# A recurrence's gate product in two halves, each half in a PSUM bank of its own

## The chip, the cores and the metric

The kernel runs on one core of one Trainium2 chip. The metric is the device time of one execution in microseconds; the time of the kernel before is the median of three runs, 2815.95 us (2813.88 to 2817.95). The rows come from one profiled execution of the same kernel. Times are in us unless marked ns. In the rows PE is TensorE's matmuls, PEld its weight loads, DVE is VectorE, ACT is ScalarE and POOL is GpSimd; a q behind the name stands for that engine's sequencer. L298 is line 298 of the kernel.

## What is computed

A block with a gated recurrence and a feed-forward part over x of 4 x 2048 x 256 float32. The part that the change touches is the recurrence:

```python
z = sigmoid(einsum('bld,ed->ble', x, Wg) + bg)
def step(h, inp):
    x_t, z_t = inp
    pred_x = h @ Wr.T + br
    error = x_t - pred_x
    h_new = decay_factor * h + one_minus * (z_t * error)
    return (h_new, h_new)
_, ys = jax.lax.scan(step, h0, (x_t_first, z_t_first))
```

After it come a layer norm, an output projection, the residual, and a feed-forward part: attention over 16 heads plus a mixture of 8 experts (the two best of each token). That part is most of the kernel's time and stays as it is.

## The kernel before

The order of the whole is: `normalise_and_gate` (layer norm and gate), `prepare_sweeps`, `sweep` (the recurrence), `look_at_defect`, a second `sweep` that runs only where the first has not settled (it does not run in the profile), `project_states`, and `feed_forward`.

The recurrence is long (2048 steps), so the kernel cuts each of the 4 sequences into 64 chunks of 32 steps. All 256 chunks run side by side as lanes, in two groups of 128 lanes (`GL`). A sweep takes all lanes through their 32 steps; then each chunk's start is set to the end of the chunk before it, and the next sweep begins. There are 4 sweeps (`SWEEPS`), hence 128 steps with two groups each.

The state lies transposed: 128 partitions hold one half of the 256 features, `m` = 0 or 1 says which half (`DH` = 2), and the columns are the 128 lanes of a group. With the gate's factor `gain` and the input's part `drive` made beforehand, a step of one group is

- TensorE, L320: `pred` = Wr times the state. For each output half `m` two products over the input halves `q` are added up in PSUM. In float32 the profile shows each as two matmuls, so 8 for a group in a step.
- ScalarE, L328: `kept` = decay factor times the state, one instruction for each half; L342 copies the state into the history.
- POOL, L352: `free` = `kept` + `drive`, one instruction for each half.
- VectorE, L298: `bent` = `pred` times `gain`, one instruction for both halves. L305: the new state = `free` - `bent`, one instruction for both halves.

Each engine has its own program, a loop over sweeps and a loop over steps, and within a step it takes group 0 and then group 1. The order is fixed by hand. What is late is settled by semaphores: `state_ready` releases TensorE and ScalarE, `kept_ready` releases POOL (half by half), `pred_ready` the product L298, and `free_ready` and `stored` the state L305; `own` is VectorE's semaphore for its own earlier result (the state waits for the product). The thresholds grow with the sweep n and the step t, so each engine computes them in registers as it goes (the sequencer's FUSED_REGOPS and ALU_OP). `TURN` counts how often `own` is raised in a step.

The two halves of a group's `pred` lie in one PSUM bank, `pred[:, g, 0:256]`, and `pred_ready` is raised by the last matmul of the group.

Of the kernel before, what the change touches and what calls it, by code (L numbers as in the profile page):

```python
# [9 lines left out]
ALU = mybir.AluOpType  # L10
# [3 lines left out]
P = 128  # L14
B, L, D = 4, 2048, 256
DH = D // P
# [11 lines left out]
GL = LANES // 2  # L28
# [210 lines left out]
def lanes_of(ap, g):  # L239

    return ap[:, g, :, :].rearrange("p m (b c) -> p m b c", c=CHUNKS)
# [11 lines left out]
def sweep(nc, k, name, count, when=always, first=0):  # L253

    state, start = k["state"], k["start"]
    hist = k["xy"][:].rearrange("p t d -> p (t d)").rearrange("p (m t) -> p m t", m=DH)  # L260
    drive, gain = k["drive"], k["gain"]
    at_step = lambda a, g, t: a[:, :, bass.ds((t + first) * LANES + g * GL, GL)]
    S = STEPS - first
    with ExitStack() as ctx:
        sem = lambda n: ctx.enter_context(nc.semaphore(f"{name}_{n}"))
        sb = lambda n, shape, dt=F32: ctx.enter_context(nc.sbuf_tensor(f"{name}_{n}", shape, dt))
        ps = lambda n, shape, dt=F32: ctx.enter_context(nc.psum_tensor(f"{name}_{n}", shape, dt))
        kept = sb("kept", [P, 2, DH, GL])
        free = sb("free", [P, 2, DH, GL])
        bent = sb("bent", [P, 2, DH, GL])  # L270
        pred = ps("pred", [P, 2, 512])
        own = sem("own")
        state_ready = [sem(f"state_ready{g}") for g in range(2)]
        kept_ready = [sem(f"kept_ready{g}") for g in range(2)]
        free_ready = [sem(f"free_ready{g}") for g in range(2)]
        pred_ready = [sem(f"pred_ready{g}") for g in range(2)]
        stored = [sem(f"stored{g}") for g in range(2)]
        block = ctx.enter_context(nc.Block())
        TURN = 2

        @block.vector
        def _(vec):
            with when(vec), vec.Fori(0, count) as n:
                mine = Steps(own, n * (4 + TURN * S))

                for g in range(2):
                    for m in range(DH):
                        mine.add(nc.vector.tensor_copy(lanes_of(start, g)[:, m, :, 1:CHUNKS],
                                                       lanes_of(state, g)[:, m, :, 0:CHUNKS - 1]))
                mine.wait(vec)  # L290
                for g in range(2):
                    nc.vector.tensor_copy(state[:, g, :, :], start[:, g, :, :]).then_inc(state_ready[g], 1)
                with vec.Fori(0, S) as t:
                    turn = Steps(own, n * (4 + TURN * S) + 4 + t * TURN)
                    for g in range(2):

                        vec.wait_ge(pred_ready[g], n * S + t + 1)
                        turn.add(nc.vector.tensor_tensor(bent[:, g, :, :], pred[:, g, 0:DH * GL].rearrange("p (m c) -> p m c", m=DH),  # L298
                                                         at_step(gain, g, t), ALU.mult))
                        turn.wait(vec)  # L300

                        vec.wait_ge(free_ready[g], n * S + t + 1)

                        vec.wait_ge(stored[g], n * S + t + 1)
                        nc.vector.tensor_tensor(state[:, g, :, :], free[:, g, :, :], bent[:, g, :, :],  # L305
                                                ALU.subtract).then_inc(state_ready[g], 1)
                for g in range(2):
                    vec.wait_ge(state_ready[g], (n + 1) * (S + 1))
                    vec.wait_ge(stored[g], (n + 1) * S + 1)

        @block.tensor
        def _(pe):
            with when(pe), pe.Fori(0, count) as n:
                with pe.Fori(0, S) as t:
                    for g in range(2):

                        pe.wait_ge(state_ready[g], n * (S + 1) + t + 1)
                        for m in range(DH):
                            for q in range(DH):
                                ins = nc.tensor.matmul(pred[:, g, m * GL:(m + 1) * GL], k["wr"][:, q, m * P:(m + 1) * P],  # L320
                                                       state[:, g, q, :], start=(q == 0), stop=(q == DH - 1))
                        ins.then_inc(pred_ready[g], 1)

        @block.scalar
        def _(act):
            def keep_state(g):
                for m in range(DH):
                    nc.scalar.activation(kept[:, g, m, :], state[:, g, m, :], ACT.Copy,  # L328
                                         scale=k["keep"][:, m:m + 1]).then_inc(kept_ready[g], 1)

            for g in range(2):
                act.sem_inc(stored[g], 1)
            with when(act), act.Fori(0, count) as n:
                for g in range(2):
                    act.wait_ge(state_ready[g], n * (S + 1) + 1)
                    keep_state(g)
                with act.Fori(0, S) as t:
                    for g in range(2):

                        act.wait_ge(state_ready[g], n * (S + 1) + t + 2)  # L340
                        keep_state(g)
                        nc.scalar.copy(at_step(hist, g, t), state[:, g, :, :]).then_inc(stored[g], 1)  # L342

        @block.gpsimd
        def _(pool):
            with when(pool), pool.Fori(0, count) as n:
                with pool.Fori(0, S) as t:
                    for g in range(2):
                        for m in range(DH):

                            pool.wait_ge(kept_ready[g], (n * (S + 1) + t) * DH + m + 1)
                            ins = nc.gpsimd.tensor_tensor(free[:, g, m, :], kept[:, g, m, :], at_step(drive, g, t)[:, m, :], ALU.add)  # L352
                        ins.then_inc(free_ready[g], 1)
# [954 lines left out]
def build(nc, io):  # L1308
    with ExitStack() as ctx:
# [8 lines left out]
        with ExitStack() as scan:  # L1318
            sb2 = lambda name, shape, dt=F32: scan.enter_context(nc.sbuf_tensor(name, shape, dt))
            k["xy"] = sb2("xy", [P, TILES, D])  # L1320
            inner = scan.enter_context(ExitStack())
            sb2 = lambda name, shape, dt=F32: inner.enter_context(nc.sbuf_tensor(name, shape, dt))
            k["gain"] = sb2("gain", [P, DH, T])
            k["drive"] = sb2("drive", [P, DH, T])
            gate, k["of_gate"] = ExitStack(), []
            normalise_and_gate(nc, k, gate)
            k["state"] = sb2("state", [P, 2, DH, GL])
            k["start"] = sb2("start", [P, 2, DH, GL])
            k["ones"] = sb2("ones", [P, P])
            k["wr"] = sb2("wr", [P, DH, D])  # L1330
            k["agree"] = sb2("agree", [1, 1], I32)
            k["wr_in"] = inner.enter_context(nc.semaphore("wr_in"))
            prepare_sweeps(nc, k)
            gate.close()
            sweep(nc, k, "sweep", SWEEPS)
            look_at_defect(nc, k)

            sweep(nc, k, "rest", CHUNKS, unless(k["agree"]))
            inner.close()
            project_states(nc, k)  # L1340
# [42 lines left out]
```

## Time and profile before

| | |
|---|---|
| median of three runs | 2815.95 us (2813.88 to 2817.95) |
| the profiled execution | 2821.58 us, its span 2819.7 us |
| busy in the span | PE 94%, PEld 46%, DVE 41%, ACT 84%, POOL 12% |
| mean granted TensorE clock | 0.979 |

The busy shares are means over stages with different limits: most of the span is the feed-forward part, where PE and ACT are busy nearly all the time. The recurrence lies between 108 and 426 us. The profile is read for that stretch alone: in the windows, each engine's busy time in it; in the timeline, the start and the length of each instruction and, in brackets, how long the engine was idle before it and whose signal ended that.

### The profile page before, as it was taken

The numbers are of one execution on the slowest core, as the hardware profiler recorded it, in microseconds if no ns is written. First come the engines' busy times: TensorE is split into PE (matmuls) and PEld (weight loads), VectorE is DVE, ScalarE is ACT, GpSimd is POOL, SyncE is SP. The second block draws the span as 40 slices with busy tenths as digits, with TensorE's granted clock in tenths as the row PEclk, the third lists the DMA queues.
The fourth block names the chain that finished last, engine by engine and source line by source line (L and its number), as shares of the span: only waits on it lengthen the run. The fifth ranks groups of instructions, "written<-read, shape, count | busy, mean of one in ns | idle before, by whom it ended". The sixth has DMA issues, their size and how long they took to land.

```text
span 2819.7 us, 49364 instructions
## 1 busy us (share of the span) xinstructions
PE 2660.0 (94%) x17696; PEld 1307.5 (46%) x17696; DVE 1151.4 (41%) x2432; ACT 2374.8 (84%) x3212; POOL 327.9 (12%) x564
## 2 busy tenths in 40 slices
PE   5888896799999999999999999999999999999999
PEld 3577785553333334534333345333333453433333
DVE  7577778663222223632222236222222362232222
ACT  5677784279999997699999986999999869999998
POOL 0377782400000000000000001000000010000000
PEclk9999998899999999999999999999999999999999
DMA  3000003680404001904040018140400081404000
GB/s 124 4 0 0 0 0 104 237 193 11 58 1 72 1 12 50 224 15 58 1 73 1 8 46 226 20 58 1 73 1 8 31 238 22 58 1 58 1 9 23
DMA packets 78296, 149.55 MB, mean 53 GB/s; under 512 B 9816, under 2 KB 39768, under 8 KB 73368
## 3 DMA queue, kind: packets, MB, share of 16 engines
q1 hardware_dynamic: 78104, 146.96, 23.2%
q8 instruction: 125, 2.05, 0.3%
q14 instruction: 67, 0.55, 0.1%
HBM read 95.35 MB, written 51.45 MB: 52 GB/s over the span
## 4 chain that ended last, share of the span: by engine, by line
PE 76%; DVE 3%; ACT 1%; issue 1%; DVEq 0%
PE att_pv_ps L1065 34%; PE att_s_ps L1054 23%; PE att_x_ps L1086 14%; PE pr_q_ps L780 2%; PE att_x_ps L1074 1%; PE pr_v_ps L789 1%; DVE pr_piece L895 1%; PE pr_xT_ps L761 0%; DVE pr_peaks L897 0%; ACT att_probs L1130 0%; ACT pr_piece L823 0%; DVE xt L849 0%; PE pr_xT_ps L776 0%; ACT xt L805 0%; PE att_pv_ps L1091 0%
## 5 line engine op out<-in xcount | busy, mean ns | idle before, releaser
L1130 ACT ACTIVATE att_probs<-att_s_ps 128x1024 f32<-128x1024 f32 x2048 | 1937.8, 1029 | 124.3 <-PE att_s_ps L1054 109.1
L1065 PE MATMUL att_pv_ps<-att_probs,values 128*17 128x512 f32 x8192 | 985.2, 599 | 0.0
L1054 PE MATMUL att_s_ps<-qst,kst 50*128 50x512 f32 x4096 | 727.6, 442 | 2.5 <-ACT att_probs L1130 1.1
L1168 DVE TENSOR_TENSOR att_biased<-att_x_ps,att_bpair 128x512 f32<-128x512 f32 x256 | 177.1, 692 | 1124.5 <-PE att_x_ps L1086 1124.5
L1054 PEld LDWEIGHTS att_s_ps<-qst,kst 50*128 50x128 f32 x4096 | 330.3, 186 | 610.7 <-ACT att_probs L1130 531.2
L1086 PE MATMUL att_x_ps<-att_wp,xt 128*128 128x512 f32 x1536 | 425.0, 412 | 0.0
L1065 PEld LDWEIGHTS att_pv_ps<-att_probs,values 128*17 128x17 f32 x8192 | 187.6, 96 | 493.6 <-issue 326.2
L1086 PEld LDWEIGHTS att_x_ps<-att_wp,xt 128*128 128x128 f32 x1536 | 268.5, 188 | 130.7 <-issue 84.4
L320 PE MATMUL sweep_pred<-state,wr 128*128 128x128 f32 x2048 | 270.3, 287 | 53.6 <-DVE state L305 34.0
L320 PEld LDWEIGHTS sweep_pred<-state,wr 128*128 128x128 f32 x2048 | 246.3, 196 | 78.2 <-DVE state L305 57.4
L352 POOL TENSOR_TENSOR sweep_free<-sweep_kept,drive 128x128 f32<-128x128 f32 x512 | 251.5, 515 | 172.6 <-ACT sweep_kept L328 170.2
L1171 DVE SCALAR_TENSOR_TENSOR acc<-att_biased,share,acc 128x256 f32<-128x256 f32 x512 | 248.3, 485 | 18.2
L328 ACT ACTIVATE sweep_kept<-state,keep 128x128 f32<-128x128 f32 x528 | 182.6, 393 | 76.9 <-DVE state L305 65.7
L1213 POOL TENSOR_SCALAR pr_xn<-acc,mean,rstd 128x256 f32<-128x256 f32 x32 | 38.6, 1227 | 1698.6 <-DMA acc<-x 1698.6
L298 DVE TENSOR_TENSOR sweep_bent<-sweep_pred,gain 128x256 f32<-128x256 f32 x256 | 108.7, 425 | 72.1 <-PE sweep_pred L320 71.0
L305 DVE TENSOR_TENSOR state<-sweep_free,sweep_bent 128x256 f32<-128x256 f32 x256 | 121.0, 473 | 8.8
L1148 DVE COPY att_mixed<-att_pv_ps 128x512 f32<-128x512 f32 x64 | 44.3, 692 | 180.5 <-PE att_pv_ps L1065 179.9
L780 PE MATMUL pr_q_ps<-xt,wq 128*128 128x512 f32 x384 | 104.0, 416 | 13.8 <-DVE xt L849 8.2
L823 ACT ACTIVATE pr_piece<-pr_q_ps,vec 128x512 fp32r<-128x512 f32 x64 | 44.3, 692 | 75.3 <-PE pr_q_ps L780 72.6
L342 ACT COPY xy<-state 128x256 f32 x256 | 99.4, 388 | 0.0
L780 PEld LDWEIGHTS pr_q_ps<-xt,wq 128*128 128x128 f32 x384 | 71.7, 196 | 37.5 <-DVE pr_piece L895 14.5
L1154 DVE RECIPROCAL att_inv<-att_x_ps 128x16 f32<-128x16 f32 x64 | 16.5, 258 | 128.5 <-PE att_x_ps L1074 128.5
(139 smaller groups left out, 1138.5 us busy)
## 6 DMA issues: line engine op xcount, KB each, us to landing
pieces<-pr_piece SPq DMA_DIRECT2D x64, 512.0 KB, 4.3
qst<-pieces SPq DMA_DIRECT2D x72, 256.0 KB
kst<-pieces SPq DMA_DIRECT2D x72, 256.0 KB
xy<-in_x SPq DMA_DIRECT2D x16, 512.0 KB, 7.6
proj_x<-in_x SPq DMA_DIRECT2D x16, 512.0 KB, 4.7
x<-proj_x SPq DMA_DIRECT2D x16, 512.0 KB, 2.9
acc<-x SPq DMA_DIRECT2D x16, 512.0 KB, 5.8
att_wpair<-in_wexp SPq DMA_DIRECT2D x16, 512.0 KB, 25.4
```

The source lines that it names most:

```text
L298: turn.add(nc.vector.tensor_tensor(bent[:, g, :, :], pred[:, g, 0:DH * GL].rearrange("p (m c) -> p m c", m=DH), at_step(gain, g, t), ALU.m ...
L305: nc.vector.tensor_tensor(state[:, g, :, :], free[:, g, :, :], bent[:, g, :, :], ALU.subtract).then_inc(state_ready[g], 1)
L320: ins = nc.tensor.matmul(pred[:, g, m * GL:(m + 1) * GL], k["wr"][:, q, m * P:(m + 1) * P], state[:, g, q, :], start=(q == 0), stop=(q == ...
L328: nc.scalar.activation(kept[:, g, m, :], state[:, g, m, :], ACT.Copy, scale=k["keep"][:, m:m + 1]).then_inc(kept_ready[g], 1)
L352: ins = nc.gpsimd.tensor_tensor(free[:, g, m, :], kept[:, g, m, :], at_step(drive, g, t)[:, m, :], ALU.add)
L780: ins = nc.tensor.matmul(q_ps[:, n % 2, :], wq[:, w_part, q, o * P:(o + 1) * P], xt[:, x_part, q, g * SPAN:(g + 1) * SPAN], start=(y == 0) ...
L1054: ins = nc.tensor.matmul(s_ps[:, u % BANKS, h, :], kst[rows, g % 2, pair, kt * P:(kt + 1) * P], qst[rows, g % 2, pair, it * SPAN:(it + 1) ...
L1065: ins = nc.tensor.matmul(pv_ps[32 * h:32 * h + VC, :], values[:, kt, g * GH + h, :], probs[:, (2 * key + h // 2) % SLOTS_OF_PROBS, h % 2, ...
L1086: ins = nc.tensor.matmul(x_ps[:], xt[:, x_part, q, at], wp[:, g % 2, w_part, q, :], start=(i == 0), stop=(i == len(PIECES) - 1))
L1130: nc.scalar.activation(probs[:, u % SLOTS_OF_PROBS, :, :], s_ps[:, u % BANKS, :, :], ACT.Exp, scale=HD ** -0.5).then_inc(a["exp_done"].sem, 1)
L1168: nc.vector.tensor_tensor(biased[:], x_ps[:], bpair[:, g % 2, :], ALU.add).then_inc(a["x_taken"].sem, 1)
L1171: mine.add(nc.vector.scalar_tensor_tensor(out=at, in0=biased[:, e * D:(e + 1) * D], scalar=share[:, t, 2 * g + e:2 * g + e + 1], in1=at, o ...
```

## The change

`pred` gets a bank for each half of each group. The last matmul of each half raises `pred_ready`, so it counts twice as fast. VectorE waits for each half and multiplies it by itself; the state still waits for both. `TURN` follows the number of products.

```diff
-        pred = ps("pred", [P, 2, 512])
+        pred = ps("pred", [P, 2, DH, 512])
...
-        TURN = 2
+        TURN = 2 * DH
...
-                        vec.wait_ge(pred_ready[g], n * S + t + 1)
-                        turn.add(nc.vector.tensor_tensor(bent[:, g, :, :], pred[:, g, 0:DH * GL].rearrange("p (m c) -> p m c", m=DH),
-                                                         at_step(gain, g, t), ALU.mult))
+                        for m in range(DH):
+                            vec.wait_ge(pred_ready[g], (n * S + t) * DH + m + 1)
+                            turn.add(nc.vector.tensor_tensor(bent[:, g, m, :], pred[:, g, m, 0:GL], at_step(gain, g, t)[:, m, :], ALU.mult))
...
                         for m in range(DH):
                             for q in range(DH):
-                                ins = nc.tensor.matmul(pred[:, g, m * GL:(m + 1) * GL], k["wr"][:, q, m * P:(m + 1) * P],
+                                ins = nc.tensor.matmul(pred[:, g, m, 0:GL], k["wr"][:, q, m * P:(m + 1) * P],
                                                        state[:, g, q, :], start=(q == 0), stop=(q == DH - 1))
-                        ins.then_inc(pred_ready[g], 1)
+                            ins.then_inc(pred_ready[g], 1)
```

## Rows read from the trace of the kernel before

**Rows 1.** The page: span, and two groups of instructions (busy us, mean ns | idle before).

```profile
span 2819.7 us, 49364 instructions
...
L1168 DVE TENSOR_TENSOR att_biased<-att_x_ps,att_bpair 128x512 f32<-128x512 f32 x256 | 177.1, 692 | 1124.5 <-PE att_x_ps L1086 1124.5
...
L298 DVE TENSOR_TENSOR sweep_bent<-sweep_pred,gain 128x256 f32<-128x256 f32 x256 | 108.7, 425 | 72.1 <-PE sweep_pred L320 71.0
```

**Rows 2.** Windows of the sweeps: length; busy PE, PEld, DVE, ACT, POOL; clock.

```profile
108.60:187.60 79.00, 67.66 (x512) 61.56 (x512) 58.71 (x130) 61.05 (x193) 65.12 (x128) 0.98 0.00 0
190.10:268.60 78.50, 67.62 (x512) 61.52 (x512) 58.63 (x130) 60.91 (x193) 65.12 (x128) 0.98 0.00 0
271.20:347.50 76.30, 67.02 (x512) 61.11 (x512) 55.51 (x130) 61.49 (x196) 60.70 (x128) 0.98 0.00 0
350.00:425.90 75.90, 67.05 (x510) 61.14 (x509) 54.88 (x128) 60.41 (x194) 60.22 (x128) 0.97 0.00 0
```

**Rows 3.** Timeline of DVE: state of group 0, third and last step, sweeps 2, 3.

```profile
197.85 0.42 DVE L305 TENSOR_TENSOR state<-sweep_free,sweep_bent 128x256 f32<-128x256 f32 x1
...
267.19 0.42 DVE L305 TENSOR_TENSOR state<-sweep_free,sweep_bent 128x256 f32<-128x256 f32 x1
...
279.08 0.44 DVE L305 TENSOR_TENSOR state<-sweep_free,sweep_bent 128x256 f32<-128x256 f32 x1
...
345.19 0.47 DVE L305 TENSOR_TENSOR state<-sweep_free,sweep_bent 128x256 f32<-128x256 f32 x1
```

**Rows 4.** Timeline of DVE, one step of sweep 3 (start, length, instruction, [idle before]).

```profile
301.88 0.45 DVE L305 TENSOR_TENSOR state<-sweep_free,sweep_bent 128x256 f32<-128x256 f32 x1
302.31 0.42 DVE L298 TENSOR_TENSOR sweep_bent<-sweep_pred,gain 128x256 f32<-128x256 f32 x1
...
303.68 0.42 DVE L298 TENSOR_TENSOR sweep_bent<-sweep_pred,gain 128x256 f32<-128x256 f32 x1 [0.49 <-PE sweep_pred L320]
304.14 0.48 DVE L305 TENSOR_TENSOR state<-sweep_free,sweep_bent 128x256 f32<-128x256 f32 x1
```

**Rows 5.** Timeline of ACT and POOL in the same step, one instruction a row.

```profile
302.36 0.40 ACT L328 ACTIVATE sweep_kept<-state,keep 128x128 f32<-128x128 f32 x1 [0.39 <-DVE state L305]
...
303.01 0.50 POOL L352 TENSOR_TENSOR sweep_free<-sweep_kept,drive 128x128 f32<-128x128 f32 x1 [0.38 <-ACT sweep_kept L328]
303.47 0.45 POOL L352 TENSOR_TENSOR sweep_free<-sweep_kept,drive 128x128 f32<-128x128 f32 x1
303.88 0.45 POOL L352 TENSOR_TENSOR sweep_free<-sweep_kept,drive 128x128 f32<-128x128 f32 x1
```

**Rows 6.** Timeline of DVE, one step of sweep 2.

```profile
244.61 0.60 DVE L305 TENSOR_TENSOR state<-sweep_free,sweep_bent 128x256 f32<-128x256 f32 x1
245.19 0.43 DVE L298 TENSOR_TENSOR sweep_bent<-sweep_pred,gain 128x256 f32<-128x256 f32 x1
245.65 0.42 DVE L305 TENSOR_TENSOR state<-sweep_free,sweep_bent 128x256 f32<-128x256 f32 x1
246.57 0.42 DVE L298 TENSOR_TENSOR sweep_bent<-sweep_pred,gain 128x256 f32<-128x256 f32 x1 [0.49 <-PE sweep_pred L320]
247.03 0.55 DVE L305 TENSOR_TENSOR state<-sweep_free,sweep_bent 128x256 f32<-128x256 f32 x1
```

**Rows 7.** Timeline of POOL in the same step, one instruction a row.

```profile
245.82 0.56 POOL L352 TENSOR_TENSOR sweep_free<-sweep_kept,drive 128x128 f32<-128x128 f32 x1 [0.30 <-ACT sweep_kept L328]
246.35 0.45 POOL L352 TENSOR_TENSOR sweep_free<-sweep_kept,drive 128x128 f32<-128x128 f32 x1
246.84 0.45 POOL L352 TENSOR_TENSOR sweep_free<-sweep_kept,drive 128x128 f32<-128x128 f32 x1
```

**Rows 8.** One line's instructions: L401 (ns min/median/max, first and last start).

```profile
L401 DVE TENSOR_TENSOR defect_gap<-state,start x4: 284/284/291, 428.0 to 428.6; 128x126 f32<-128x126 f32 x4
```

**Rows 9.** Timeline of DVE after the sweeps: the same four, merged.

```profile
427.98 0.89 DVE L401 TENSOR_TENSOR defect_gap<-state,start 128x126 f32<-128x126 f32 x4
```

**Rows 10.** One line's instructions: the sequencer's at L298, which carry the wait.

```profile
L298 DVEq FUSED_REGOPS  x256: 57/57/77, 111.0 to 424.0; - x128
```

## The prediction

> **What bounds it now.** I read the page first, then the four sweeps as windows, then the VectorE timeline of single steps, and last the ScalarE and POOL instructions of the same steps. The page [rows 1] shows the cut piece: 256 products `bent` of 425 ns, before which VectorE sat idle for 71.0 us because TensorE had not delivered; that idle time is what the change aims at. The windows [rows 2] show that the recurrence is 79.0 + 78.5 + 76.3 + 75.9 = 309.7 us of the 2819.7 us span; the diff touches nothing else, so 2510 us stand. No engine fills these windows: TensorE is busy for 67 to 68 us of each, POOL for 60 to 65, ScalarE for 60 to 61, VectorE for 55 to 59. So a step is bound by a circle of waits, not by one engine's work, and the circle must be found.
>
> The states of group 0 give the length of a step [rows 3]: in sweep 2 (267.19 - 197.85)/29 = 2.39 us, in sweep 3 (345.19 - 279.08)/29 = 2.28 us. The same instructions run at two paces; by the lengths in the windows, sweep 1 goes with sweep 2, sweep 4 with sweep 3. I call them the slow and the fast rhythm.
>
> **The circle of the fast rhythm.** State 0 (group 0's update) ends at 301.88 + 0.45 = 302.33 [rows 4]. ScalarE starts `kept` at 302.36, it takes 0.40; POOL starts its first addition at 303.01 (0.25 later), which takes 0.50; the second starts at 303.47, the third (the first of group 1) at 303.88 and ends at 304.33 [rows 5]. Meanwhile the product of group 0, released by TensorE, ran from 303.68 to 304.10, and state 0 started at 304.14, but it took 0.48 instead of the 0.42 that it takes undisturbed [rows 6]: it ended at 304.62, 0.29 after POOL's instruction. The reader is to see that a state and a POOL addition never run side by side: whichever started second ends about 0.3 after the first, 0.29 for a state behind POOL [rows 4, 5], 0.31 for POOL behind a state (state 0 ends at 245.65 + 0.42 = 246.07, the addition begun at 245.82 ends at 246.38 [rows 6, 7]). The product, which has one input in PSUM, runs beside POOL at its 0.42.
>
> The Trainium skill (SBUF — State Buffer, section Who interferes with whom) states this as a lock: a VectorE instruction with two SBUF inputs and a GpSimd instruction that reads SBUF share a read interface, and the second to issue is fully blocked until the first finishes. The trace agrees on the order; a whole 0.42 behind the blocker, as the rule might be read, would end state 0 at 304.75, and the row says 304.62.
>
> So the fast circle is 0.03 + 0.40 + 0.25 + 0.50 - 0.04 + 0.45 - 0.04 + 0.45 + 0.29 = 2.29: state 0, ScalarE, three POOL additions, the port, state 0. Neither TensorE nor a product is in it.
>
> **The change, part by part.**
> *The halves themselves.* A VectorE product with a PSUM input takes 692 ns for 512 columns and 425 for 256 [rows 1]: 1.04 ns a column, so 128 columns take 425 - 133 = 292 ns. The trace has no two such halves in a row. Nearest are four independent 128x126 VectorE instructions of 284 ns [rows 8] that together take 0.89 [rows 9]: (0.89 - 0.28)/3 = 0.20 from start to start, so the next one starts about 0.08 before the last ends. A pair thus takes 0.20 + 0.29 = 0.49 where one instruction took 0.42: plus 0.07 where both halves are ready, minus 0.13 where only the second is waited for. Bounds of the spacing: 0.20 from that row, 0.29 if the halves do not overlap at all.
>
> The Trainium skill (VectorE: DVE Perf Modes, section The DRAIN you can't avoid) speaks against the split: the next operation cannot start until the pipe is empty, though it adds that one which is not held starts earlier. By the first sentence a pair would take 0.58; the row of the four says 0.49.
>
> *The new wait.* Each half has a wait of its own, carried by a register instruction of 57 ns on VectorE's sequencer [rows 10]. It runs beside the half before it, which covers 0.20. If that cover is too short (further register work for the new thresholds), the spacing grows towards the upper bound above. Behind this wait VectorE holds the second half and the state, and for the state wait TensorE and ScalarE; they wait for the second half of the matmuls already today.
>
> *TensorE.* The same 8 matmuls of 4 pairs in the same order, one more signal per group, two more banks: nothing. First matmul and last product are as before, so the second half's data come when the whole came before.
>
> *Group 0, fast rhythm.* The first half falls into the 0.49 us that VectorE is idle ahead of 303.68 [rows 4]. The second starts at 303.68, as the whole does now, and ends at 303.97; state 0 asks at 304.01 instead of 304.14. POOL's third addition has started at 303.88, by 0.13 earlier. The state waits behind it and ends at 304.62, as now. The 0.13 turn into a longer state (0.61 instead of 0.48).
>
> *Group 1, fast rhythm.* Its product starts at 302.31, at the end of state 0 [rows 4]: VectorE, not TensorE, is late. The halves may start 0.08 before the state's end and take 0.49: the same end within 0.01. Together: 2.29 in every step against a mean of 2.28, so +0.01 on 62 steps (31 intervals in each of two sweeps) = +0.6 us.
>
> *Slow rhythm.* Here state 1 is the one behind POOL: the product of group 1 ends at 246.99, state 1 starts at 247.03, POOL's addition began at 246.84 and ends at 247.29, state 1 ends at 247.58 [rows 6, 7]. With halves it asks at 246.57 + 0.29 + 0.03 = 246.89, still 0.05 behind POOL. The gain is lost again. And the product of group 0 (245.19) is not waiting for TensorE: a pair moves state 0 by +0.07, and the addition that is behind it (245.82) with it. Written as a circle from the end of state 1: product of group 0 0.02 to 0.08 before it, 0.20 + 0.29 + 0.03 + 0.42 to the end of state 0, 0.31 to the end of the addition, then -0.03 + 0.45, 0.04 + 0.45, and 0.29: 2.45 less 0.02 to 0.08, 2.37 to 2.43. Before: 2.39. I take 2.39, since the start is set by the loop's turn of registers, which may come either way: 0 us, bounds 62 x (-0.02 to +0.04) = -1.2 to +2.5.
>
> *Sum*: +0.6 us. The profiled execution took 2821.58 us, 5.6 above the median 2815.95 of the three runs; the sum is a difference, so I put it on the median: 2816.5. One sweep that changes rhythm moves the time by 31 x 0.11 = 3.4 us, about the 4.07 us between the lowest and the highest of the three runs.
>
> **The rivals.**
> *Slower: VectorE becomes the circle.* Place: between the two halves. If the second half starts 0.29 after the first (no overlap, or register work of that length), every pair costs 0.09 more. In the fast rhythm state 1 then ends 0.09 later, and the first addition, already held by it (0.50 instead of 0.45), with it; in the slow rhythm state 0 does. 62 + 62 + a few steps at sweep starts, 126 x 0.09 = +11 us: 2828. It decides from a spacing of 0.25 on (0.045 x 126 = 5.6 us). For it: a semaphore wait stands between the halves, which the four instructions did not have. Against: 57 ns of register work has 200 to hide in. Chance 0.20. It is also what the Trainium skill's sentence on the empty pipe (VectorE: DVE Perf Modes, section The DRAIN you can't avoid) would make of the pair.
>
> *Faster: the states get the port first.* Then the 0.13 survive in every step: 126 x 0.13 = -16 us, 2799.5. For: the margin in the slow rhythm is 0.05. Against: 0.13 in the fast one, and POOL's start hangs on ScalarE and POOL alone. Chance 0.06.
>
> *Faster: all sweeps fall into the fast rhythm*, since the first steps of a sweep are timed anew: 62 x 0.11 = -6.8 us, 2809. For: two of four do it already. Against: the circle of the slow rhythm stays closed. Chance 0.10.
>
> *Forecast*: both circles hold, 0.62, its own range 2812 to 2822 (the bounds above and one sweep's rhythm either way). 0.02 for the rest.
>
> **How the numbers follow.** A difference of 0.2%, 5.6 us, is about what can be told from none. Faster by more: the two faster cases less the part of the second that falls short, 0.13. Slower by more: the slower case and a tail of the forecast, 0.21. The rest 0.66. The range takes in the fast-rhythm case and the slower case, 2809 to 2828, and leaves out the 2799.5 and little else.
>
> **What would show it.** Right: 512 products of about 292 ns; the states no shorter but longer in the fast rhythm, state 0 near 0.6; POOL's additions as long as before; steps of 2.28 to 2.30 or 2.37 to 2.43. Wrong: second halves that start over 0.25 behind the first where both are ready (the slower rival); states back at 0.42 and POOL's additions longer (the port's order turned); steps under 2.25.

## The result: five microseconds faster, and not by the halves alone

The changed kernel takes 2812.32 us, median of 20 runs (2808.81 to 2814.98). The kernel before took 2817.3 us beside it, also 20 runs (2812.17 to 2819.77). The ratio is 0.9983, 95% interval 0.9977 to 0.9990: 5.0 us or 0.17% less. The forecast was 2816.5, no difference; the time lies inside the range, near its lower end. What happened looks like what the prediction had as its rival "all sweeps fall into the fast rhythm", with 1 chance in 10.

The first view of the profile after is its page. The groups answer to [rows 1]; columns are busy us, mean ns, idle before with its releaser.

```profile
span 2809.7 us, 50132 instructions
...
L352 POOL TENSOR_TENSOR sweep_free<-sweep_kept,drive 128x128 f32<-128x128 f32 x512 | 243.6, 505 | 171.2 <-ACT sweep_kept L328 171.2
...
L299 DVE TENSOR_TENSOR sweep_bent<-sweep_pred,gain 128x128 f32<-128x128 f32 x512 | 135.6, 284 | 32.8 <-issue 19.5
L305 DVE TENSOR_TENSOR state<-sweep_free,sweep_bent 128x256 f32<-128x256 f32 x256 | 112.7, 440 | 29.0 <-DVE sweep_bent L299 24.5
```

Of the 32.8 us that VectorE is idle ahead of the products, 19.5 are "issue", time in which it waited for nothing that the profile shows. For TensorE it waits here (us, times):

```profile
  PE sweep_pred L320: 7.3, 11
```

Before it was 71.0 us, so the change removed nearly all of the wait it aimed at. The time followed by 5. New on the page are 29.0 us of idle time ahead of the states, which do not wait for another engine but for the product just before them.

The windows of the sweeps (length; busy PE, PEld, DVE, ACT, POOL; clock) answer to [rows 2]:

```profile
109.40:184.80 75.40, 65.94 (x506) 59.98 (x504) 59.21 (x191) 60.31 (x192) 59.60 (x126) 0.98 0.00 0
186.60:261.20 74.60, 64.89 (x508) 58.79 (x506) 59.13 (x192) 60.67 (x194) 60.85 (x128) 1.00 0.00 0
263.70:339.40 75.70, 65.96 (x507) 59.81 (x505) 59.53 (x192) 60.38 (x192) 60.24 (x127) 0.99 0.00 0
341.80:417.30 75.50, 66.00 (x506) 59.90 (x505) 59.37 (x191) 60.28 (x192) 60.12 (x127) 0.98 0.00 0
```

Before, two windows were near 79 and two near 76; now all four are between 74.6 and 75.7. The states of group 0 in the VectorE timeline, third and last step of sweeps 2 and 4, answer to [rows 3]:

```profile
192.18 0.45 DVE L305 TENSOR_TENSOR state<-sweep_free,sweep_bent 128x256 f32<-128x256 f32 x1 [0.19 <-DVE sweep_bent L299]
...
258.40 0.44 DVE L305 TENSOR_TENSOR state<-sweep_free,sweep_bent 128x256 f32<-128x256 f32 x1 [0.19 <-DVE sweep_bent L299]
...
348.27 0.44 DVE L305 TENSOR_TENSOR state<-sweep_free,sweep_bent 128x256 f32<-128x256 f32 x1 [0.19 <-DVE sweep_bent L299]
...
414.48 0.44 DVE L305 TENSOR_TENSOR state<-sweep_free,sweep_bent 128x256 f32<-128x256 f32 x1 [0.19 <-DVE sweep_bent L299]
```

(258.40 - 192.18)/29 = 2.283 and (414.48 - 348.27)/29 = 2.283 us: the fast rhythm's own pace. Sweep 1 has it too; sweep 3 has 2.293, as its first steps are slow (more of this under the counts). The pace is no quicker than the quicker one of before, but no sweep stays in the slow rhythm. One step of sweep 2, in the VectorE timeline, answers to [rows 4]:

```profile
230.17 0.63 DVE L299 TENSOR_TENSOR sweep_bent<-sweep_pred,gain 128x128 f32<-128x128 f32 x2 [0.16 <-issue]
231.00 0.44 DVE L305 TENSOR_TENSOR state<-sweep_free,sweep_bent 128x256 f32<-128x256 f32 x1 [0.19 <-DVE sweep_bent L299]
231.36 0.47 DVE L299 TENSOR_TENSOR sweep_bent<-sweep_pred,gain 128x128 f32<-128x128 f32 x2
231.87 0.42 DVE L305 TENSOR_TENSOR state<-sweep_free,sweep_bent 128x256 f32<-128x256 f32 x1
```

and POOL's second, third and fourth addition of that step to [rows 5]:

```profile
230.29 0.45 POOL L352 TENSOR_TENSOR sweep_free<-sweep_kept,drive 128x128 f32<-128x128 f32 x1
230.71 0.45 POOL L352 TENSOR_TENSOR sweep_free<-sweep_kept,drive 128x128 f32<-128x128 f32 x1
231.12 0.63 POOL L352 TENSOR_TENSOR sweep_free<-sweep_kept,drive 128x128 f32<-128x128 f32 x1
```

State 0 ends at 231.44, 0.28 after POOL's third addition (231.16), as before. But it does not get there by asking early and waiting. The pair ends at 230.80, and the state starts only at 231.00: 0.20 (0.19 in the row), where [rows 4] have 0.04, from 303.68 + 0.42 = 304.10 to 304.14. What fills the gap is a register instruction on VectorE's sequencer that was not there before (one line's instructions, ns min/median/max):

```profile
L302 DVEq ALU_OP  x128: 40/40/40, 110.1 to 414.3; - x128
```

It is at the wait for `free_ready`, once a step (128 times), ahead of state 0 alone. Before, this wait's threshold `n * S + t + 1` was the same number as that of `pred_ready`, and nothing stood at L302. In the changed kernel `pred_ready` counts twice as fast, the numbers differ, and the program computes one more. It takes 40 ns itself; the state starts 0.16 later for it. In the trace one can see why: before, the waits for `free_ready` and `stored` are passed while the product runs, and the state itself waits for the product. Now the register instruction carries the wait for the product, so it starts 0.04 after the pair's end, and the waits for `stored` and `free_ready` come behind it.

### The profile page after: what moved, and what is told of

Its sections match the earlier page's. It is cut to its first block, busy times and chain, and to the rows that moved or that the text cites. A ratio compares the mean times of both kernels' runs of the same rounds, so it can differ in the third digit from the quotient of the medians.

```text
span 2809.7 us, 50132 instructions
## 1 busy us (share of the span) xinstructions
PE 2660.3 (95%) x17696; PEld 1305.6 (46%) x17696; DVE 1162.7 (41%) x2688; ACT 2373.8 (84%) x3212; POOL 319.9 (11%) x564
## 4 chain that ended last, share of the span: by engine, by line
PE 77%; DVE 3%; ACT 1%; issue 1%; DVEq 0%
PE att_pv_ps L1065 34%; PE att_s_ps L1054 23%; PE att_x_ps L1086 14%; PE pr_q_ps L780 2%; PE att_x_ps L1074 1%; PE pr_v_ps L789 1%; DVE pr_piece L895 1%; PE pr_xT_ps L761 0%; DVE pr_peaks L897 0%; ACT att_probs L1130 0%; ACT pr_piece L823 0%; DVE xt L849 0%; PE pr_xT_ps L776 0%; ACT xt L805 0%; PE att_pv_ps L1091 0%
## 5 line engine op out<-in xcount | busy, mean ns | idle before, releaser
L352 POOL TENSOR_TENSOR sweep_free<-sweep_kept,drive 128x128 f32<-128x128 f32 x512 | 243.6, 505 | 171.2 <-ACT sweep_kept L328 171.2
L299 DVE TENSOR_TENSOR sweep_bent<-sweep_pred,gain 128x128 f32<-128x128 f32 x512 | 135.6, 284 | 32.8 <-issue 19.5
L305 DVE TENSOR_TENSOR state<-sweep_free,sweep_bent 128x256 f32<-128x256 f32 x256 | 112.7, 440 | 29.0 <-DVE sweep_bent L299 24.5
```

The source lines that it names most:

```text
L299: turn.add(nc.vector.tensor_tensor(bent[:, g, m, :], pred[:, g, m, 0:GL], at_step(gain, g, t)[:, m, :], ALU.mult))
```

## The experiments

Two things were thus changed, the halves and a register instruction. The first four kernels take them apart, all beside the same 24 runs of the kernel before (2814.05 us).

**The register instruction alone.** The kernel before, with POOL raising `free_ready` once per addition, so that its threshold differs from the others as it does in the changed kernel:

```diff
-                        vec.wait_ge(free_ready[g], n * S + t + 1)
+                        vec.wait_ge(free_ready[g], (n * S + t) * DH + DH)
...
-                        ins.then_inc(free_ready[g], 1)
+                            ins.then_inc(free_ready[g], 1)
```

> The kernel before, with free_ready raised by each half of POOL's addition, so that its threshold needs a register of its own: only the register operation that the change brings between the product and the state, no halves. Port order (the change won because state 0 asks for the port about 0.16 us later where TensorE is not waited for, and loses nothing where it is): here nothing comes earlier, so in the fast rhythm state 0 asks at 304.14 + 0.16 = 304.30, behind the start of POOL's fourth addition (304.29), and two additions of 0.41 go ahead of it: clearly slower, +15 to +50 us. Early halves (the gain is the first half's earlier delivery): no gain is left and the operation costs at most 0.16 x 126 = +20 us, state 0 still behind one addition. No effect of the register operation: 0 us.

2856.98 us, ratio 1.0144 (1.0126 to 1.0163): 43 us slower, 2.67 us a step in all four sweeps. The register instruction is a FUSED_REGOPS of 53 ns here, and the state starts 0.21 after the product. VectorE timeline of one step, and below it POOL's third and fourth addition:

```profile
231.10 0.42 DVE L298 TENSOR_TENSOR sweep_bent<-sweep_pred,gain 128x256 f32<-128x256 f32 x1 [0.56 <-PE sweep_pred L320]
231.73 0.68 DVE L305 TENSOR_TENSOR state<-sweep_free,sweep_bent 128x256 f32<-128x256 f32 x1 [0.21 <-DVE sweep_bent L298]
```

```profile
231.26 0.46 POOL L352 TENSOR_TENSOR sweep_free<-sweep_kept,drive 128x128 f32<-128x128 f32 x1
...
231.67 0.46 POOL L352 TENSOR_TENSOR sweep_free<-sweep_kept,drive 128x128 f32<-128x128 f32 x1
```

The state is ready to start 0.06 after POOL's fourth addition (231.67), so it lets two additions pass instead of one and ends 0.28 after the fourth (232.13 to 232.41). A delay of 0.16 costs a whole addition: 2.67 - 2.28 = 0.39 a step against the fast rhythm and 0.28 against the slow one, over 62 steps of each in the profiled execution 62 x 0.39 + 62 x 0.28 = 42 us. The time lies where the order at the port had put it. The port turns a small delay into a large one, or into nothing: the state of the fast rhythm waits 0.48 - 0.42 = 0.06 behind POOL [rows 4, 6], so a delay under that is free, and one of 0.16 is not.

**The halves alone.** The changed kernel, with `free_ready` raised per addition and `stored` counted by two, so that all thresholds are one number again and no instruction stands at L302:

```diff
-                        vec.wait_ge(free_ready[g], n * S + t + 1)
+                        vec.wait_ge(free_ready[g], (n * S + t) * DH + DH)
...
-                        vec.wait_ge(stored[g], n * S + t + 1)
+                        vec.wait_ge(stored[g], (n * S + t) * DH + DH)
```

> The changed kernel with free_ready and stored counted in the same steps as pred_ready, so that the extra register operation ahead of state 0 goes; halves and banks stay. Port order: without the delay state 0 can again ask ahead of POOL's third addition, the slow rhythm is back in some sweeps (2.34 to 2.40 us a step, others 2.28), and the time goes back to within 2 us of the kernel before, +3 to +5 us against the changed one. Early halves: at least as fast as the changed kernel, -5 us against before, and up to 0.16 x 126 = 20 us faster than it.

2811.72 us, ratio 0.9992 (0.9983 to 1.0001): no difference that can be told. Three sweeps run at 2.283, one at 2.388. A step of each rhythm on VectorE:

```profile
229.66 0.63 DVE L299 TENSOR_TENSOR sweep_bent<-sweep_pred,gain 128x128 f32<-128x128 f32 x2 [0.17 <-issue]
230.33 0.60 DVE L305 TENSOR_TENSOR state<-sweep_free,sweep_bent 128x256 f32<-128x256 f32 x1
...
300.21 0.42 DVE L305 TENSOR_TENSOR state<-sweep_free,sweep_bent 128x256 f32<-128x256 f32 x1
...
301.11 0.29 DVE L299 TENSOR_TENSOR sweep_bent<-sweep_pred,gain 128x128 f32<-128x128 f32 x1 [0.15 <-PE sweep_pred L320]
301.45 0.68 DVE L305 TENSOR_TENSOR state<-sweep_free,sweep_bent 128x256 f32<-128x256 f32 x1
```

and the POOL additions that stand ahead of the first and the third of these states, with the one behind the second:

```profile
230.19 0.46 POOL L352 TENSOR_TENSOR sweep_free<-sweep_kept,drive 128x128 f32<-128x128 f32 x1
...
300.36 0.59 POOL L352 TENSOR_TENSOR sweep_free<-sweep_kept,drive 128x128 f32<-128x128 f32 x1 [0.29 <-ACT sweep_kept L328]
...
301.40 0.45 POOL L352 TENSOR_TENSOR sweep_free<-sweep_kept,drive 128x128 f32<-128x128 f32 x1
```

This is the kernel that the prediction described. In the fast rhythm state 0 asks at 230.33, 0.14 after POOL's third addition, and takes 0.60: the 0.13 of the halves went into a longer state. In the slow one state 1 asks 0.05 behind POOL's addition and takes 0.68. The gains are lost at the port, and the slow rhythm still exists.

**The banks alone**, with one product that reads both halves:

```diff
-        pred = ps("pred", [P, 2, 512])
+        pred = ps("pred", [P, 2, DH, 512])
...
-pred[:, g, 0:DH * GL].rearrange("p (m c) -> p m c", m=DH)
+pred[:, g, :, 0:GL]
```

> The kernel before with each half of pred in a bank of its own, one product that reads both banks and one signal: the banks alone. Port order and early halves alike: no change, within 1.5 us of before, both rhythms present (2.39 and 2.28 us a step). Banks as the cause: -5 us.

2813.94 us, ratio 0.9998 (0.9989 to 1.0007), steps of 2.28 and 2.39: banks cost and bring nothing.

**Halves with one signal**: both halves wait for the whole product.

```diff
+                        vec.wait_ge(pred_ready[g], n * S + t + 1)
                         for m in range(DH):
-                            vec.wait_ge(pred_ready[g], (n * S + t) * DH + m + 1)
...
-                            ins.then_inc(pred_ready[g], 1)
+                        ins.then_inc(pred_ready[g], 1)
```

> The changed kernel with one signal for the whole product and a wait for it ahead of the two halves: the pair of instructions without early delivery and without the extra register operation. Port order: state 0 is later by the pair's 0.07 in both rhythms, which is less than the 0.15 to the next addition; fast steps 2.30 to 2.32, slow ones 2.40 to 2.42 where they occur; 0 to +5 us against before. Early halves: the gain is gone and the pair costs 0.07 to 0.09 in both groups where it is on the path, +9 to +11 us.

2823.73 us, ratio 1.0030 (1.0018 to 1.0042): 9.7 us more. Two sweeps run at 2.32 a step, two at 2.45. The first is as the port order had it, the second was too low there by 0.03 to 0.05, and the time lies outside its 0 to +5 and inside the rival's +9 to +11. So this run does not speak for the port order; it shows that splitting without the earlier first half costs.

**The port taken away.** If the port swallows what the halves give, a state that does not read `bent` from SBUF should show the gain. The next four kernels write the product back into its PSUM bank, and the state reads it there, so that only one of its inputs is in SBUF. (The kernel before, beside them: 2815.9 us, 16 runs.) The edit, shortened, here for the kernel before:

```diff
-                        turn.add(nc.vector.tensor_tensor(bent[:, g, :, :], pred...
+                        turn.add(nc.vector.tensor_tensor(pred[:, g, 0:DH * GL]..., pred...
...
-free[:, g, :, :], bent[:, g, :, :],
+free[:, g, :, :], pred[:, g, 0:DH * GL]...,
```

> The kernel before with the product written back into its PSUM bank instead of SBUF, so that the state has one SBUF input only; no halves. Port order: the state no longer meets POOL at the port; states 0.42, POOL additions 0.45 everywhere, one rhythm. A step is then a group's own circle, 1.36 from a state's end to its product, 0.42 product, 0.03, 0.42 state: 2.23 us in every sweep, -5 us against four fast sweeps and about -12 against a mixture: -6 to -13 us. If the port is not the cause: 0 us, both rhythms.

> The changed kernel with the product in PSUM, the extra register operation ahead of state 0 still there. Port order: group 0's circle is 1.36 + 0.29 + 0.19 + 0.42 = 2.26 us, group 1's is shorter and follows: 2.26 a step, -4 to -10 us against before, no better than the whole product in PSUM. If the register operation costs nothing by itself: 2.10 us a step, about -28 us.

> The product in PSUM, the halves, and no extra register operation (thresholds in step). Port order: both groups' circles are 1.36 + 0.29 + 0.03 + 0.42 = 2.10 us: the 0.13 that the halves deliver earlier is left in every step: 2.10 to 2.15 a step, -22 to -30 us against before, the fastest of all. Rival (VectorE is the next bound: two pairs and two states in a row, and the loop's turn of 0.58 from state 1 to the next product): 0.20 + 0.29 + 0.03 + 0.34 + 0.20 + 0.29 + 0.03 + 0.58 = 1.96 us, below it, so it should not show; if it does, 2.2 us a step, -15 us.

> The register operation alone (as in the first experiment) with the product in PSUM, no halves. Port order: its cost without the port is its own length, 0.16 to 0.20 us a step on group 0's circle: 2.39 to 2.43 a step, +20 to +25 us against the whole product in PSUM, half of what it costs beside the port (0.28 to 0.39 a step). If its cost beside the port was its own length: the same +41 us.

| kernel | us | ratio (95%) |
|---|---|---|
| whole product in PSUM | 2806.26 | 0.9970 (0.9958 to 0.9982) |
| the same with the register instruction | 2827.22 | 1.0044 (1.0030 to 1.0057) |
| halves in PSUM with the register instruction | 2808.55 | 0.9978 (0.9969 to 0.9987) |
| halves in PSUM without it | 2791.30 | 0.9913 (0.9898 to 0.9928) |

All four times lie in the ranges expected by the port order. With the steps of the traces, group 0's states over 29 intervals, the two causes and the port make one table, in us a step:

| | no register instruction | with it |
|---|---|---|
| whole product, port shared | 2.28 or 2.39 (before) | 2.67 |
| halves, port shared | 2.28 or 2.39 | 2.28 (the change) |
| whole product in PSUM | 2.25 | 2.42 |
| halves in PSUM | 2.11 | 2.27 |

Off the port the causes add up: the halves give 0.14 or 0.15, near the 0.13 of the prediction, and the register instruction takes 0.16 or 0.17, in every sweep alike. Beside the port they do not: alone, the halves are worth nothing and the instruction costs up to 0.39, and together they cost nothing in the fast rhythm. The page of the whole product in PSUM has POOL at 455 ns and the state at 421, both undisturbed:

```profile
L352 POOL TENSOR_TENSOR sweep_free<-sweep_kept,drive 128x128 f32<-128x128 f32 x512 | 220.6, 455 | 190.2 <-ACT sweep_kept L328 190.2
...
L305 DVE TENSOR_TENSOR state<-sweep_free,sweep_pred 128x256 f32<-128x256 f32 x256 | 107.7, 421 | 8.9
```

Halves in PSUM without the register instruction are the best version of this study, 24.6 us under the kernel before. State 0, third and last step of its first sweep, (178.35 - 117.07)/29 = 2.113:

```profile
117.07 0.42 DVE L305 TENSOR_TENSOR state<-sweep_free,sweep_pred 128x256 f32<-128x256 f32 x1
...
178.35 0.42 DVE L305 TENSOR_TENSOR state<-sweep_free,sweep_pred 128x256 f32<-128x256 f32 x1
```

**What chooses the rhythm.** The theory now: a sweep keeps the order that its first steps put VectorE and POOL in, and with the register instruction the slow order cannot hold, so the changed kernel must come back to 2.28 even if it is pushed out. Three kernels push every sweep in step 8, by a fill of 512 columns on VectorE (0.49 us) ahead of group 1's product; that is work the kernel does not have. A fourth has no push but puts a plain delay in the place of the register instruction (an 80-column copy ahead of state 0, in the halves alone). The kernel before, beside these four: 2813.65 us, 22 runs. The push, shortened:

```diff
+                        if late and g:
+                            nc.vector.memset(idle[:], 0.0)
...
-                with vec.Fori(0, S) as t:
+                with vec.Fori(0, 8) as t: step(t)
+                step(8, True)
+                with vec.Fori(9, S) as t: step(t)
```

> The kernel before, with a memset of 0.49 us on VectorE ahead of group 1's product in step 8 of each sweep (the loop is run as steps 0 to 7, step 8 written out, steps 9 to 31). In the fast rhythm it delays group 1 by about 0.4 us once; in the slow one it falls into VectorE's idle time. Port order: state 0 of the next step then asks ahead of POOL's third addition and the sweep goes on in the slow rhythm: steps 9 to 31 at 2.39 us in all four sweeps, +3 to +8 us against before. Rhythm fixed by the first steps alone: the delay is made up within a few steps, some sweeps at 2.28.

2820.63 us, ratio 1.0028 (1.0017 to 1.0038). Sweeps 1 and 3 are slow from their start, at 2.38; sweeps 2 and 4 run at 2.28 up to the push. From there to the end, 23 steps, all four run at 2.35, not the 2.39 expected: the order, once changed, stays.

> The changed kernel with the same push. Port order: state 0 always asks behind the start of POOL's third addition, so the slow rhythm cannot hold: steps at 2.28 us again soon after step 8 in all four sweeps, -2 to -6 us against before. If the changed kernel only happens to start its sweeps in the fast rhythm: pushed into the slow one like the kernel before, 2.38 to 2.41 us a step, 0 to +4 us.

2833.80 us, ratio 1.0076 (1.0062 to 1.0090). **Neither expectation held.** The sweeps run at 2.28 ahead of step 8 (the first after two slow steps), and do not come back: they go on at 2.52, 20 us slower in all. VectorE timeline, 43 us behind a push, and POOL's addition of the same moment:

```profile
257.20 0.68 DVE L308 TENSOR_TENSOR state<-sweep_free,sweep_bent 128x256 f32<-128x256 f32 x1 [0.18 <-POOL sweep_free L360]
257.81 0.47 DVE L302 TENSOR_TENSOR sweep_bent<-sweep_pred,gain 128x128 f32<-128x128 f32 x2
258.48 0.43 DVE L308 TENSOR_TENSOR state<-sweep_free,sweep_bent 128x256 f32<-128x256 f32 x1 [0.19 <-DVE sweep_bent L302]
...
259.72 0.68 DVE L308 TENSOR_TENSOR state<-sweep_free,sweep_bent 128x256 f32<-128x256 f32 x1 [0.18 <-POOL sweep_free L360]
```

```profile
258.50 0.72 POOL L360 TENSOR_TENSOR sweep_free<-sweep_kept,drive 128x128 f32<-128x128 f32 x1 [0.30 <-ACT sweep_kept L336]
```

State 0 still starts ahead of POOL's addition, by 0.02 (258.48 against 258.50), where it does so by 0.17 in the kernel before [rows 6, 7] and by 0.15 in the halves alone (300.21 against 300.36). With this lead the slow order can hold, and with the register instruction inside its circle a step is 2.52 where the pushed kernel before has 2.35.

But the push brings a second difference: steps 9 to 31 are a loop of their own, L313, and its turn is shorter than that of steps 0 to 7, L310. The turn's register instruction on VectorE's sequencer takes 70 ns instead of 160; in the changed kernel itself it takes 160 (ns min/median/max):

```profile
L310 DVEq FUSED_REGOPS  x32: 160/160/179, 106.6 to 377.1; - x32
...
L313 DVEq FUSED_REGOPS  x92: 70/70/77, 130.4 to 437.4; - x92
```

With it goes a larger lead of state 0: in the pushed halves alone, the next run, it grows from 0.15 to 0.18 behind the push, in sweeps that are slow from their start. So this run does not say what the slow order does in the changed kernel's own loop. That has to be read, and counted, in sweeps that nothing has pushed.

> The halves without the extra register operation, with the push of step 8. Port order: the push takes sweeps into the slow rhythm where they stay, 2.39 us a step in most of the four sweeps, +1 to +7 us against before. If the halves themselves keep the fast rhythm: 2.28 in all sweeps, like the changed kernel.

2820.84 us, ratio 1.0025 (1.0015 to 1.0035). The halves alone behave like the kernel before: two sweeps slow from the start at 2.39, two at 2.28 up to the push, all at 2.36 behind it.

The plain delay, in the halves alone:

```diff
+                        if g == 0:
+                            turn.add(nc.vector.tensor_copy(idle[:], pred[:, g, 0, 0:80]))
                         turn.wait(vec)
```

> The halves without the extra register operation, but with a copy of 80 PSUM columns on VectorE between the pair and state 0, on which the state waits: state 0 starts about 0.19 us after the pair by other means. Port order: as the changed kernel, no slow sweep, 2.28 to 2.29 us a step, -3 to -6 us against before. If the register operation helps in another way than by its delay: as the halves without it, slow sweeps among them.

2811.46 us, ratio 0.9994 (0.9985 to 1.0003). Half a miss: three sweeps at 2.28, but one at 2.53 in the profiled run, the longest of its eleven (2807.66 to 2821.05).

**Counting sweeps.** Four of the kernels, with 28 sweeps more work (one run each, so steps are read from the trace, not times compared):

```diff
-SWEEPS = 4
+SWEEPS = 32
```

> The kernel before with 32 sweeps instead of 4 (each begins anew, the result has settled after the fourth): how many of 32 sweeps fall into the slow rhythm. Rarer entrance (the change makes the slow rhythm rarer, it can still hold): 10 to 20 of 32 slow, at 2.39 us a step. Chance alone: the same share as in the changed kernel.

> The changed kernel with 32 sweeps. Rarer entrance: 0 to 4 of 32 slow, these at 2.52 us a step. Chance alone (none of its 8 unpushed sweeps was slow by luck): 10 or more of 32 slow.

> The halves without the extra register operation, with 32 sweeps. If that operation is what keeps sweeps out of the slow rhythm: 8 to 20 of 32 slow, at 2.36 to 2.39 us a step. If the halves are: 0 to 4 of 32.

> The halves with the copy of 80 columns ahead of state 0 in place of the register operation, with 32 sweeps. If the delay of state 0 is what does it: 0 to 8 of 32 slow, at 2.53 us a step. If it is something else in the register operation: 8 to 20 of 32 slow.

Slow sweeps: 1 of 32 in the kernel before (5004.38 us), 0 in the changed one (4997.18), 1 in the halves alone (5010.85), 4 in those with the plain delay (5026.61), at 2.53. A miss for the first and third, where many were expected: in so regular a row of sweeps one starts like the other, so 32 are hardly more evidence than a few. So two kernels had an empty loop ahead of each sweep, two turns longer each time:

```diff
+                with vec.Fori(0, n * 2 + 1):
+                    pass
                 mine.wait(vec)
```

> The halves without the extra register operation, 32 sweeps, and ahead of each sweep an empty loop on VectorE whose length grows by two turns from sweep to sweep, so that no sweep starts like the one before it. If the register operation is what keeps sweeps out of the slow rhythm: 8 to 20 of 32 slow, at 2.39 us a step. If the halves keep them out: 0 to 3 of 32.

> The changed kernel with the same growing pauses ahead of its 32 sweeps. If the register operation keeps sweeps out of the slow rhythm: 0 to 4 of 32 slow, at 2.52 us a step, the others 2.28. If it does not: about as many as without it, 8 or more.

The halves alone have 10 slow sweeps of 32 (5301.87 us), the changed kernel none (5278.61). State 0, third and last step of the tenth sweep, in the halves alone and then in the changed kernel:

```profile
852.17 0.42 DVE L307 TENSOR_TENSOR state<-sweep_free,sweep_bent 128x256 f32<-128x256 f32 x1
...
921.45 0.42 DVE L307 TENSOR_TENSOR state<-sweep_free,sweep_bent 128x256 f32<-128x256 f32 x1
```

```profile
843.14 0.44 DVE L307 TENSOR_TENSOR state<-sweep_free,sweep_bent 128x256 f32<-128x256 f32 x1 [0.19 <-DVE sweep_bent L301]
...
909.35 0.45 DVE L307 TENSOR_TENSOR state<-sweep_free,sweep_bent 128x256 f32<-128x256 f32 x1 [0.19 <-DVE sweep_bent L301]
```

69.28/29 = 2.389 against 66.21/29 = 2.283; the mark of the register instruction, 0.19 ahead of the state, is in the second only. Over all profiles, sweeps that nothing had pushed yet: 14 slow of 72 in the halves alone, 0 of 72 in the changed kernel.

**How a sweep leaves the slow order.** These counts are of whole sweeps; the first steps say more. The slow order, in which state 1 and not state 0 waits for POOL, stands in the first two steps of 14 of the 72 sweeps in the halves alone, and all 14 keep it, up to the push or the end. In the changed kernel it stands there in 14 of 72 as well, and all 14 lose it, 12 in the third step and 2 in the fifth. Sweep 3 of the changed kernel's own profile is one of them. States on VectorE, the second of them of group 1, and POOL's additions, several to a row:

```profile
267.63 0.42 DVE L305 TENSOR_TENSOR state<-sweep_free,sweep_bent 128x256 f32<-128x256 f32 x1 [0.19 <-DVE sweep_bent L299]
...
268.88 0.68 DVE L305 TENSOR_TENSOR state<-sweep_free,sweep_bent 128x256 f32<-128x256 f32 x1 [0.18 <-POOL sweep_free L352]
...
270.18 0.73 DVE L305 TENSOR_TENSOR state<-sweep_free,sweep_bent 128x256 f32<-128x256 f32 x1 [0.19 <-DVE sweep_bent L299]
...
272.75 0.44 DVE L305 TENSOR_TENSOR state<-sweep_free,sweep_bent 128x256 f32<-128x256 f32 x1 [0.19 <-DVE sweep_bent L299]
```

```profile
267.65 2.22 POOL L352 TENSOR_TENSOR sweep_free<-sweep_kept,drive 128x128 f32<-128x128 f32 x4 [0.89 <-ACT sweep_kept L328]
270.17 1.05 POOL L352 TENSOR_TENSOR sweep_free<-sweep_kept,drive 128x128 f32<-128x128 f32 x2 [0.30 <-ACT sweep_kept L328]
```

At 267.63 state 0 is first, by 0.02. At 270.18 POOL is first, by 0.01: the state waits and takes 0.73, and from the next step on the order is the fast one. In all 14 sweeps the step that turns the order is one in which POOL starts 0.007 to 0.018 ahead. In the halves alone state 0 leads by 0.14 to 0.16 in the slow sweeps, from the third step on, and the 0.16 of the register instruction uses this up: 0.15 - 0.16 = -0.01. With the 0.18 behind the push it leaves the 0.02 seen there. The plain delay leaves leads between -0.003 and 0.010, and the 5 of its 36 sweeps that are slow stay slow; a hundredth of a microsecond lies between it and the changed kernel.

With the halves in place, then, the register instruction does not keep a sweep from starting in the slow rhythm; it keeps it from staying there, as the theory had it for the kernel's own loop. This rests on the traces; by the times the two kernels' intervals against the kernel before (0.9983 to 1.0001 and 0.9977 to 0.9990) overlap.

## Why the prediction was wrong, step by step

**The wrong step is "The new wait".** It looked for register work "between the halves", where 0.20 covers 57 ns. That much held: 256 such instructions stand there, and a pair still takes 0.47 (231.36 in the step above). But new thresholds also end the sharing of old ones, and the instruction that this adds stands behind the pair and ahead of state 0, where nothing covers it: 0.16 a step. The diff shows it to a reader who compares the waits ahead of one instruction: `pred_ready` and `free_ready` had the same number and now have not.

**From it followed that the mix of rhythms would stay** ("the circle of the slow rhythm stays closed"). That term stood in the sum at 0 us. The circle needs state 0 to ask ahead of POOL's addition, 0.15 in the halves alone, and the unforeseen 0.16 use up that lead: 14 of 72 sweeps still start in the slow rhythm, and none stays in it. Only with the shorter turn behind the push does the circle stay closed, at 2.52. The rival had the outcome, but as its reason that the first steps are timed anew; as many sweeps start slow with the instruction as without it. So its nearness to the measured time is in part luck. Its size was -6.8 us, two slow sweeps of 3.4 us each; measured are -5.0, which would be 5.0/3.4 = 1.5 slow sweeps in a mean run of the kernel before. That is argued, as only profiled runs show their sweeps. A profile shows whole numbers of them: two of four in the kernel before, one of four in that with the banks alone.

**The fast circle held**: 2.29 forecast, 2.283 measured, with and without the register instruction. Its place in the sum explains why a harmful instruction did no harm: the halves make state 0 early by 0.13, [rows 4] had 0.06 more of waiting, and 0.16 fit into 0.19. State 0 takes 0.44 instead of the 0.61 forecast; without the instruction it takes 0.60.

**The halves** were sized rightly: 292 ns forecast, 284 in the mean; a pair takes 0.47 where both are ready, forecast 0.49. The second half starts 0.20 after the first, so the slower rival, which needed a spacing over 0.25, is out. The Trainium skill (VectorE: DVE Perf Modes, section The DRAIN you can't avoid) has one sentence that would have made the pair 0.58, on the empty pipe, and one by which an operation that is not held starts earlier; the 0.20 go with the second.

**The port** decided, as forecast, and the four kernels that free the state from it show it. The Trainium skill (SBUF — State Buffer, section Who interferes with whom) names two inputs in SBUF as the condition; with one input moved to PSUM the state is back at 421 ns and POOL at 455, and this condition holds by these rows. **TensorE and the banks** cost nothing, as forecast. The prediction's **margin of 0.05** in the slow rhythm was 0.05 in the halves alone.

**Still open.** What in a sweep's first steps chooses the rhythm was not found. That the order turns on a hundredth of a microsecond is read from the steps in which it turned; no run set the lead to one value after another. Whether the state loses its 0.16 if the program waits for `free_ready` ahead of the product was not tried. And of the one-signal kernel's 9.7 us, the 2.45 of its slow sweeps was not worked out.

## What to carry to other kernels

When a change alters how fast a semaphore counts, compare its threshold with those of all waits ahead of the same instruction: thresholds that stop being one number each add register work, which can end up behind the wait for the engine's own result, and here one such instruction alone was worth 0.16 us a step off the port and up to 0.39 beside it. Where two engines hold each other up over SBUF, price an edit by the order in which they ask, not by its length, and look first for a way out of the contention: the same halves, with thresholds kept equal, gave nothing that can be told beside it and 2806.26 - 2791.30 = 15 us with the intermediate in PSUM. A time that is a mix of two rhythms has to be read sweep by sweep, since a median hides which of them moved.

## What the runs showed of the hardware that was not expected

The same register instruction was worth nothing, 0.16 or 0.39 us a step in three settings of one program: hidden behind an addition that the state waits for anyway, off the port, and where it made the state miss its place by 0.06. Both orders keep themselves up over 23 steps and more, at 2.28 and at 2.35 to 2.53 us a step, and 0.007 us by which POOL came first were enough to turn one into the other for the rest of a sweep. And a 40 ns instruction on the sequencer that waits for the product moved the start of what follows by 0.16. Least expected was that it did good: an instruction of the kind that costs 43 us by itself is, by the sweeps that leave the slow rhythm, what made the changed kernel faster.
